# Fourth layer's node phase: another layout of the vector terms, GpSimd arithmetic beside VectorE's, stacked matmul operands

## The edit

In the node phase the weights `u011` and `u101` are reordered on the host so that the summed index is innermost in the products and in `prod1`, and the reduction reads it with unit stride. GpSimd, which had nothing to do in the phase, makes the upper half of `q0`, the parts of `q1` and the two additions of `q1`. `x0` and `a0` stand side by side in `both` and are turned at once; `u011` and `u101` lie in one half of the partitions each, with zeros in the other half, so the turned pair is the stationary operand of all four matmuls. The three matmuls with `lu1` become one with a block-diagonal `lu1`. There are four PSUM banks for the products in place of three, and the turns of the next tile's inputs stand before the last two groups rather than behind them.

```diff
...
@@ -739,14 +739,16 @@
                       (mv[v, o + 2 * V:o + P], io["L3_gnn_wm110"], c_msg * 3 ** -0.5)]
         rest = [(m.u000[:], io["L3_gnn_wu000"].rearrange("(n r) w -> r n w", r=P), c_u0),
                 (m.u110[:], io["L3_gnn_wu110"].rearrange("(n r) w -> r n w", r=P), c_u0 * 3 ** -0.5),
-                (m.u011[:], io["L3_gnn_wu011"], c_u1), (m.u101[:], io["L3_gnn_wu101"], c_u1),
-                (m.lu0[:], io["L3_gnn_lu0"], S ** -0.5), (m.lu1[:], io["L3_gnn_lu1"], V ** -0.5)]
+                (m.u011[0:S, :], io["L3_gnn_wu011"], c_u1), (m.u101[S:P, :], io["L3_gnn_wu101"], c_u1),
+                (m.lu0[0:S, :], io["L3_gnn_lu0"], S ** -0.5)]
+        rest += [(m.lu1[d * V:(d + 1) * V, d * V:(d + 1) * V], io["L3_gnn_lu1"], V ** -0.5) for d in range(3)]
...
+                sp.wait_ge(s["rest_zeroed"], 4)
...
+                nc.vector.memset(m.u011[S:P, :], 0.0).then_inc(s["rest_zeroed"], 1)
+                nc.vector.memset(m.u101[0:S, :], 0.0).then_inc(s["rest_zeroed"], 1)
+                nc.vector.memset(m.lu0[S:P, :], 0.0).then_inc(s["rest_zeroed"], 1)
+                nc.vector.memset(m.lu1[:], 0.0).then_inc(s["rest_zeroed"], 1)
...
-    G, NY1 = (N0 + N1) // 4, 4
+    G, NY1, HU = (N0 + N1) // 4, 4, S // 2
...
         sums, xs, a = sb("sums", [P, TPC, D]), sb("xs", [P, D]), sb("a", [P, D])
-        x_T, a0T = sb("x_T", [S, 4 * P]), sb("a0T", [S, P])
+        both = sb("both", [P, 2 * S])
+        xa_T, x1T = sb("xa_T", [P, P]), sb("x1T", [3 * V, P])
         q0, q1 = sb("q0", [P, S, S]), sb("q1", [P, V, V])
         qT = sb("qT", [P, 4 * P])
         halves, parts, prod1 = [sb(name, shape, 1)[0] for name, shape in
-                                (("halves", [P, 2, D]), ("parts", [P, 3, V, V]), ("prod1", [P, 3, S, V]))]
+                                (("halves", [P, 2, D]), ("parts", [P, 3, V, V]), ("prod1", [P, 3, V, S]))]
         vectors = ctx.enter_context(nc.sbuf_tensor(m.tag + "un_vectors", [P, NT, 3 * V], F32))
-        p_x, p_a, p_out = ps("x"), ps("a"), ps("out")
-        p_y, p_t = [ps(f"y{n}") for n in range(3)], [ps(f"t{n}") for n in range(2)]
-        tt = nc.vector.tensor_tensor
+        p_x, p_out = ps("x"), ps("out")
+        p_y, p_t = [ps(f"y{n}") for n in range(4)], [ps(f"t{n}") for n in range(2)]
+        by_axis = lambda f: f[:, S:D].rearrange("p (d v) -> p d v", d=3)
 
         def turns(eng, body):
 
@@ -1082,14 +1090,16 @@
                 def copy_x(t, b):
 
                     act.wait_ge(s["reduced"], t + 1)
+                    act.wait_ge(s["q1_ready"], t + 1)
+                    act.wait_ge(s["high_ready"], t + 1)
+                    act.wait_ge(s["x_turned"], t + 1)
+                    nc.scalar.copy(both[b][:, 0:S].unsqueeze(1), m.x[:, bass.ds(t, 1), 0:S])
                     nc.scalar.copy(xs[b][:].unsqueeze(1), m.x[:, bass.ds(t, 1), :]).then_inc(s["xs_ready"], 1)
 
                 def copy_turned(t, b):
-                    act.wait_ge(s["x_turned"], t + 1)
-                    nc.scalar.copy(x_T[b][:, 0:P], p_x[0:S, 0:P]).then_inc(s["x_copied"], 1)
-                    nc.scalar.copy(x_T[b][0:V, P:4 * P], p_x[0:V, P:4 * P]).then_inc(s["x_copied"], 1)
-                    act.wait_ge(s["a_turned"], t + 1)
-                    nc.scalar.copy(a0T[b][:], p_a[0:S, 0:P]).then_inc(s["a_turned_copied"], 1)
+                    act.wait_ge(s["x_turned"], t + 1 + 2)
+                    nc.scalar.copy(xa_T[b][:], p_x[:, 0:P])
+                    nc.scalar.copy(x1T[b][:], p_x[0:3 * V, P:2 * P]).then_inc(s["x_copied"], 1)
 
...
@@ -1099,10 +1109,10 @@
 
                         act.wait_ge(s["multiplied"], t * G + n + 1)
                         nc.scalar.copy(qT[n % 2][:], p_t[n % 2][:]).then_inc(s["turned_copied"], 1)
+                        if n == G - 1 and following:
+                            copy_turned(t + 1, following[0])
                     act.wait_ge(s["multiplied"], (t + 1) * G + 2)
                     nc.scalar.copy(m.h[:, bass.ds(t, 1), :], p_out[:, 0:D].unsqueeze(1)).then_inc(s["kept"], 1)
-                    if following:
-                        copy_turned(t + 1, following[0])
 
                 act.sem_inc(s["turned_copied"], 2)
                 act.sem_inc(s["kept"], 1)
...
 
+            @block.gpsimd
+            def _(pool):
+                tt = nc.gpsimd.tensor_tensor
+
+                def outer(t, b):
+
+                    pool.wait_ge(s["xs_ready"], t + 1)
+                    pool.wait_ge(s["a_made"], t + 1 + 2)
+                    pool.wait_ge(s["turned"], t * G + G)
+                    tt(q0[b][:, HU:S, :], xs[b][:, HU:S].unsqueeze(2).to_broadcast([P, HU, S]),
+                       a[b][:, 0:S].unsqueeze(1).to_broadcast([P, HU, S]), ALU.mult).then_inc(s["high_ready"], 1)
+                    tt(parts[:], by_axis(xs[b]).unsqueeze(3).to_broadcast([P, 3, V, V]),
+                       by_axis(a[b]).unsqueeze(2).to_broadcast([P, 3, V, V]), ALU.mult).then_inc(s["part_ready"], 1)
+                    pool.wait_ge(s["part_ready"], t + 1)
+                    tt(q1[b][:], parts[:, 0], parts[:, 1], ALU.add).then_inc(s["half_added"], 1)
+                    pool.wait_ge(s["half_added"], t + 1)
+                    tt(q1[b][:], q1[b][:], parts[:, 2], ALU.add).then_inc(s["q1_ready"], 1)
+                    pool.wait_ge(s["q1_ready"], t + 1 + 2)
+
+                pool.sem_inc(s["q1_ready"], 2)
+                pool.sem_inc(s["high_ready"], 2)
+                outer(0, 0)
+                turns(pool, lambda t, b, following: outer(t + 1, following[0]) if following else None)
+
             @block.tensor
             def _(pe):
                 turn, mm = nc.tensor.transpose, nc.tensor.matmul
@@ -1117,41 +1151,37 @@
                 def turn_inputs(t, b):
                     pe.wait_ge(s["xs_ready"], t + 1)
                     pe.sem_inc(s["pe_turns"], 1)
-                    turn(p_x[0:S, 0:P], xs[b][:, 0:S], m.ident[:])
-                    for d in range(3):
-                        last = turn(p_x[0:V, (1 + d) * P:(2 + d) * P], xs[b][:, S + d * V:S + (d + 1) * V], m.ident[:])
-                    last.then_inc(s["x_turned"], 1)
+
                     pe.wait_ge(s["a_made"], t + 1 + 2)
                     pe.sem_inc(s["pe_turns"], 1)
-                    turn(p_a[0:S, 0:P], a[b][:, 0:S], m.ident[:]).then_inc(s["a_turned"], 1)
+                    turn(p_x[:, 0:P], both[b][:], m.ident[:])
+                    turn(p_x[0:3 * V, P:2 * P], xs[b][:, S:D], m.ident[:]).then_inc(s["x_turned"], 1)
 
                 def for_vectors(t, b, n):
 
-                    pe.wait_ge(s["products"], t * NY1 + (3, 1, 2, 4)[n])
-                    if n == 2:
-                        pe.wait_ge(s["a_turned_copied"], t + 1)
-                    fixed, u = (x_T[b][:, 0:P], m.u011) if n < 2 else (a0T[b][:], m.u101)
-                    mm(p_y[n % 3][:], fixed, u[:, (n % 2) * 512:(n % 2 + 1) * 512], start=True,
+                    pe.wait_ge(s["products"], t * NY1 + n + 1)
+                    u = m.u011 if n < 2 else m.u101
+                    mm(p_y[n][:], xa_T[b][:], u[:, (n % 2) * 512:(n % 2 + 1) * 512], start=True,
                        stop=True).then_inc(s["y_psum"], 1)
 
                 def body(t, b, following):
-                    pe.wait_ge(s["x_copied"], 2 * t + 2)
-                    for n in range(3):
+                    pe.wait_ge(s["x_copied"], t + 1)
+                    for n in range(NY1):
                         for_vectors(t, b, n)
                     pe.wait_ge(s["kept"], t + 1)
-                    for d in range(3):
-                        mm(p_out[:, S + d * V:S + (d + 1) * V], x_T[b][0:V, (d + 1) * P:(d + 2) * P], m.lu1[:],
-                           start=True, stop=True)
-
-                    mm(p_out[:, 0:S], x_T[b][:, 0:P], m.lu0[:], start=True, stop=False)
+                    mm(p_out[:, S:D], x1T[b][:], m.lu1[:], start=True, stop=True)
+
+                    mm(p_out[:, 0:S], xa_T[b][:], m.lu0[:], start=True, stop=False)
 
                     def turn_group(n):
 
                         pe.wait_ge(s["turned_copied"], t * G + n + 1)
                         if n == 0:
-                            pe.wait_ge(s["outer_ready"], 2 * t + 1 + 1)
+                            pe.wait_ge(s["low_ready"], t + 1)
+                        if n == N0 // 8:
+                            pe.wait_ge(s["high_ready"], t + 1 + 2)
                         if n == N0 // 4:
-                            pe.wait_ge(s["outer_ready"], 2 * t + 2 + 1)
+                            pe.wait_ge(s["q1_ready"], t + 1 + 2)
                         q = q0 if n < N0 // 4 else q1
                         for k in range(4):
                             at = (4 * n + k) if q is q0 else (4 * n + k - N0)
@@ -1170,22 +1200,28 @@
                             last = mm(p_out[:, 0:S], qT[n % 2][:, k * P:(k + 1) * P], w, start=False,
                                       stop=(at == N0 + N1 - 1))
                         last.then_inc(s["multiplied"], 1)
```

(71 more changed lines are left out.)

## What the kernel has to compute

```python
agg = jax.ops.segment_sum(msgs, row, num_segments=N)
a0, a1 = _split(agg)                  # (N, 64), (N, 32, 3)
x0, x1 = _split(node_features)
u0, u1 = _tp(x0, x1, a0, a1, wu000, wu011, wu101, wu110)
ud0, ud1 = _lin(x0, x1, lu0, lu1)
return node_features + _merge(u0 + ud0, u1 + ud1)

def _tp(x0, x1, y0, y1, w000, w011, w101, w110):
    out0 = (einsum('eu,ev,uvw->ew', x0, y0, w000)
            + INV_SQRT3 * einsum('euk,evk,uvw->ew', x1, y1, w110)) / sqrt(fan0)
    out1 = (einsum('eu,evk,uvw->ewk', x0, y1, w011)
            + einsum('euk,ev,uvw->ewk', x1, y0, w101)) / sqrt(fan1)
    return out0, out1
```

## Where the time went without the edit

| what | value |
|---|---|
| time, median of 3 | 7902.31 us (7896.22 to 7919.64) |
| profiled execution | 7887.19 us, its span 7885.1 us |
| PE busy | 6322.5 us (80%) |
| DVE busy | 5275.8 us (67%) |
| ACT busy | 2873.6 us (36%) |
| POOL busy | 4214.3 us (53%) |
| last four of the 40 slices: PE | 8, 9, 8, 7 tenths |
| last four slices: DVE | 8, 8, 9, 8 tenths |
| last four slices: POOL | 0 tenths |
| last four slices: granted TensorE clock | 6, 6, 7, 6 tenths |

### Profiler output for the unedited kernel

One profiled execution on the slowest core, in us unless ns is written; L12 is line 12 of the kernel. 1 busy time (PEld: TensorE's weight loads), 2 busy tenths in 40 slices (PEclk: granted clock), 3 DMA queues, 4 the chain that ended last, 5 costly groups with the idle time before them and its releaser, 6 DMA issues. The chain is left out here.

```text
span 7885.1 us, 125489 instructions
## 1 busy us (share of the span) xinstructions
PE 6322.5 (80%) x33129; PEld 4747.5 (60%) x33129; DVE 5275.8 (67%) x11019; ACT 2873.6 (36%) x8145; POOL 4214.3 (53%) x3589
## 2 busy tenths in 40 slices
PE   3999999999958859999978999996555555558987
PEld 2888888888847735555554555554444444447776
DVE  4899999999973366666645666663444444448898
ACT  1566656656613424444423444441111111112222
POOL 1455445545543227777735777771688888860000
PEclk8999999999968979999968999996666666666676
DMA  3333333333326723333322333333566666640000
GB/s 126 79 85 86 82 84 84 85 83 84 85 63 191 192 103 68 68 68 68 68 53 83 71 71 71 71 70 118 100 88 88 89 89 88 89 60 10 10 11 14
DMA packets 528514, 629.85 MB, mean 80 GB/s; under 512 B 143122, under 2 KB 424570, under 8 KB 518690
## 3 DMA queue, kind: packets, MB, share of 16 engines
q0 software_dynamic: 256368, 324.06, 23.2%
q1 hardware_dynamic: 271922, 303.47, 12.5%
HBM read 411.12 MB, written 216.07 MB: 80 GB/s over the span
## 5 line engine op out<-in xcount | busy, mean ns | idle before, releaser
L285 POOL DMA_INDIRECT L_e_xj<-table,L_e_src_cols x1568 | 1597.4, 1019 | 576.0 <-issue 436.9
L942 POOL DMA_INDIRECT by_src<-L_e_message,L_e_index x784 | 1240.4, 1582 | 337.7 <-DMA by_src<-L_e_message,L_e_index 143.9
L386 PE MATMUL L_e_acc<-L_e_feat,L_e_onehot 128*128 128x384 f32 x3136 | 1218.1, 535 | 98.1 <-DVE L_e_feat L347 93.6
L1006 PE MATMUL L_e_mixed<-L_e_same,L_e_weighted 128*120 128x128 f32 x1568 | 385.5, 424 | 696.0 <-DVE L_e_weighted L979 696.0
L386 PEld LDWEIGHTS L_e_acc<-L_e_feat,L_e_onehot 128*128 128x128 f32 x3136 | 608.0, 204 | 548.8 <-issue 266.6
L1582 POOL DMA_INDIRECT L_ae_xj<-src_ext,L_ae_src_cols x784 | 781.4, 997 | 240.0 <-issue 240.0
L1006 PEld LDWEIGHTS L_e_mixed<-L_e_same,L_e_weighted 128*120 128x120 f32 x1568 | 325.8, 301 | 766.2 <-DVE L_e_weighted L979 766.2
L363 PEld LDWEIGHTS L_e_wgt<-L_cl_fc,L_e_hidden 64*128 64x128 f32 x3136 | 502.2, 188 | 322.2 <-issue 318.9
L1578 POOL DMA_INDIRECT L_ae_dst_win<-dst_ext,L_ae_win x196 | 225.3, 1149 | 811.1 <-DMA L_ae_scal<-in_a 742.7
L1907 PEld LDWEIGHTS L_ae_ps_val<-L_al_val_v,L_ae_xT 128*128 128x128 f32 x4704 | 620.2, 195 | 0.0
L363 PE MATMUL L_e_wgt<-L_cl_fc,L_e_hidden 64*128 64x192 f32 x3136 | 618.6, 338 | 0.0
(11 more groups left out here) (356 smaller groups left out, 14292.3 us busy)
## 6 DMA issues: line engine op xcount, KB each, us to landing
slots<-L_ae_stage SPq DMA_DIRECT2D x196, 320.0 KB, 3.0
L_ag_raw<-slots SPq DMA_DIRECT2D x49, 1280.0 KB
L_e_src_row<-in_src_rows SPq DMA_DIRECT2D x196, 256.0 KB, 3.5
L_e_xj<-table,L_e_src_cols POOLq DMA_INDIRECT x1568
L_e_window<-sums SPq DMA_DIRECT2D x196, 75.0 KB, 2.1
L_ae_xj<-src_ext,L_ae_src_cols POOLq DMA_INDIRECT x784
by_src<-L_e_message,L_e_index POOLq DMA_INDIRECT x784, 3.5
sums<-L_ut_tables SPq DMA_DIRECT2D x5, 2000.0 KB, 21.6
```

The lines of the kernel that those rows point to most:

```text
L285: nc.gpsimd.indirect_dma_start(out=xj[b][:, t, :], out_offset=None, in_=table, in_offset=IndirectOffsetOnAxis(ap=src_cols[b][:, t:t + 1], ...
L386: mm = nc.tensor.matmul(acc[b2][:, 0:4 * MID], onehot[j % 2][:, t, :], feat[j % 2][:, t, :, :].rearrange("p k c -> p (k c)"), start=(j % G ...
L942: nc.gpsimd.indirect_dma_start(out=m.by_src[t], out_offset=IndirectOffsetOnAxis(ap=index[b][:, t:t + 1], axis=0), in_=message[b][:, t, :], ...
L1006: mm = nc.tensor.matmul(mixed_ps[b % 2][0:KW, t * P:(t + 1) * P], weighted[b % 2][:, t, :, :].rearrange("p n k -> p (n k)"), same[b % 2][: ...
```

## A guess before measuring

The prediction took VectorE, and in part TensorE at its lower clock, to bound the fourth layer's node phase. Tiles of 31.7 us would fall to 24 to 25; some 7.5 us over 25 tiles, 187 us less, gave 7715 us, range 7610 to 7835.

## Measured

Run time went down by 4.4%.

The kernel took 7553.64 us (7550.92 to 7575.51, 4 runs) against 7899.5 us for the kernel before, run beside it: 0.9563 of the time before, 95% interval 0.9539 to 0.9587, so 346 us less. The profiled execution took 7575.51 us, its span 7573.7 us. From the node phase's first copy of `x` to the layer norm behind it the two traces show 804.8 us (7050.7 to 7855.5) and 457.6 us (7086.5 to 7544.1), 347 us less: the whole gain lies in this phase. The profiled executions themselves differ by 312 us only, as the phase began 36 us later in the one after; over the traces of all kernels here its start lies between 7045 and 7093 us.

What follows compares the result with a forecast made beforehand.

Steps and rivals of the forecast that it cites:

- VectorE bounds the phase, and in part TensorE at its lower clock: Fourth layer's node phase: VectorE busy for 672.7 of 760 us, TensorE's mean granted clock 0.66.
- The sizes of VectorE's terms: Node-phase tile: contiguous reduction 6.6 us in place of 10.6; VectorE left with about 16 us, with gaps 19.
- GpSimd at twice VectorE's times, 16 us and hidden: Node-phase tile: GpSimd's 7168 elements take 16 us at twice VectorE's own times, still hidden; at least 6.1 us.
- TensorE at about 18 us a tile at full clock: Node phase: TensorE's 27.3 us a tile at clock 0.66 become about 18 at full clock, 31 or more at 0.50.
- The tile of 24 to 25 us: Node phase: expected tile time, as VectorE may wait on GpSimd and TensorE still falls to 0.50 at times.
- all three engines passing at 20 us: Node phase: VectorE, TensorE and GpSimd could all get through a tile in 20 us.
- the forecast's own sum: Node phase: from tiles of 31.7 us, some 7.5 us saved over 25 tiles, 187 us less.
- The rival in which VectorE waits out GpSimd: Node phase: VectorE's half product waits out GpSimd's half and parts; tile about 30 us, time 7860 us (chance 0.1).

## Review

### Why the direction was right and the size wrong

**Main cause.** The kernel became 346 us faster because a tile of the node phase went from 31.3 to 17.4 us, and that took two reliefs at once. VectorE's work fell from about 28.4 to 16.4 us a tile: the reduction from 10.59 to 6.55 us, the outer product from 4.42 to 2.29, and 5.8 us of vector parts and additions moved to GpSimd. And TensorE, next in line, stayed at a granted clock of 1.00 (2.4 GHz), where a tile takes it 17.7 us; TensorE is what bounds a steady tile now (the mean of 17.4 us takes in early tiles of 17.0 us, in which VectorE had begun late and still set the pace). With VectorE's relief alone (operands, turns and banks of TensorE as before) the kernel took 7759 us, 144 us less than before, and a tile 24.9 us; with TensorE's part alone 7821 us, 83 us less, and a tile 28.2 us with VectorE full. The sum of the two is 227 us; the other 119 us come only from having both, as each relief by itself runs into the other engine. The lengths of the phase in the traces say the same: 804.8 us before, 643.5 and 728.3 us with one relief, 457.6 us with both.

**VectorE bounds the phase, and in part TensorE at its lower clock: right.** VectorE was busy for 672.7 of 760 us, and most of the rest was waiting for TensorE's products (in total, times, longest); the second line is its vector parts, 3.35 us a tile:

```profile
DVE L_un_prod L1216 <- PE L_un_ps_y L1134: 75.5, 21, 7.9
```

```profile
L1200 DVE TENSOR_TENSOR L_un_parts<-L_un_xs,L_un_a 128x3072 f32<-128x3072 f32 x21 | 70.4, 3350 | 0.0
```

With the changed kernel's reduction made strided again it took 7636 us and a tile 21.3 us; with GpSimd's share back on VectorE it took 7716 us and a tile 24.2 us; in both VectorE was busy for about 35.4 of 36 us in most stretches.

**The sizes of VectorE's terms: right.** A contiguous reduction was put at 6.6 us (measured 6.55), and VectorE's rest at about 16 us (measured 16.7 us busy in 18 us, so about 16.4 in a steady tile of 17.7).

**GpSimd at twice VectorE's times, 16 us and hidden: right, in part by luck.** Measured: 5.59 + 5.36 + 2.37 + 2.37 = 15.7 us. But the half product took 3.61 us where it did not wait for VectorE's; with that the sum is 13.7 us. For the products GpSimd needs 1.6 times VectorE's time (3.61 against 2.29 us, 5.36 against 3.35), for the additions 1.9 times (2.37 against 1.23). The Trainium skill ("GPSIMD Engine Reference", Performance versus the Vector engine) has 4497 ns for an addition of 2048 elements, 2.2 ns per element; the additions of 1024 here agree with 2.3 ns, while the product of 3072 elements took 5.36 us, 1.75 ns per element.

**TensorE at about 18 us a tile at full clock: right by luck.** The forecast took TensorE's busy time before, 27.3 us a tile, times the mean clock. With the old operands, turns and banks kept, one tile wholly at full clock took 20.1 us, some 19 of them busy; the changed ones take 17.7 us. The figure fits only because the change also shortened TensorE's work, for which the forecast had no term.

**The tile of 24 to 25 us: the step that failed, in both of its terms.** The forecast had all three engines passing at 20 us and put 4 to 5 us on top, because VectorE might wait on GpSimd and TensorE would still fall to 0.50 at times. Those 4 to 5 us came to nothing: VectorE's half product took 2.29 us in all tiles but the second (4.22 us), as GpSimd's stood back for it, and the clock was 1.00 in every stretch of 18 us from the second tile on. The 20 us were too high as well: they held 3 us of gaps in VectorE's 16 us, but a steady tile takes 17.7 us, 16.4 us of VectorE's work and 1.1 us of its wait for TensorE. Where TensorE's product matmuls were made to overlap, VectorE set the pace at 17.0 us a tile, busy for 35.39 of 36 us. At the measured 17.7 us in place of 24.2 the forecast's own sum, 31.7 less 17.7 over 25 tiles, gives 350 us; about 105 us of what it missed are the 4.2 us on top, 58 us the 2.3 us within the 20.

**The stacked operands and the earlier turns got no term, and the fall of the clock no cause.** With TensorE's part undone and the rest kept, a tile took 24.9 us, about the forecast's 24 to 25 (the kernel 7759 us against 7715): it had in effect priced the change without its TensorE part. In that run TensorE was busy for 34.8 of 36 us on average and never waited longer than 0.7 us in the steady tiles, and the clock still went between 0.50 and 1.00. Two pieces had to come together for it to fall. With x0 and a0 in separate operands of 64 rows a tile took 18.4 us, with the next tile's inputs turned only behind the last group 18.3 us, both at clock 1.00; with both 23.3 us, at 0.59 to 1.00. So what the change gives here is that a tile no longer starts with turns, a wait of 0.7 us and matmuls of 64 rows one after the other; undoing one of the two left the clock at 1.00. At full clock undoing one of them costs 0.9 to 1.1 us a tile in work or waits, 25 to 29 us of the kernel's time.

**Where VectorE set the pace, a lower clock cost next to nothing.** That the gain comes from TensorE not waiting for VectorE, and so keeping its clock, was tried and fell: with the reduction strided again the clock moved between 0.72 and 1.00, extra matmuls in TensorE's idle time held it at 1.00 behind the phase's start, a tile took 21.3 and 21.05 us, and the times were 7635.9 and 7636.6 us.

**The rival in which VectorE waits out GpSimd: the wait is real, but in steady tiles GpSimd has it.** The rival had VectorE's half product waiting for GpSimd's half product and parts, 30 us a tile. In the trace of the changed kernel the wait exists in both directions. Lines of its timeline:

```profile
7093.05 3.61 POOL L1132 TENSOR_TENSOR L_un_q<-L_un_xs,L_un_a 128x2048 f32<-128x2048 f32 x1 [13.96 <-ACT L_un_xs L1097]
...
7102.07 2.50 POOL L1137 TENSOR_TENSOR L_un_q<-L_un_parts 128x1024 f32<-128x1024 f32 x1
...
7102.38 2.27 DVE L1224 TENSOR_TENSOR L_un_both<-L_un_halves 128x64 f32<-128x64 f32 x1
...
7104.65 2.46 POOL L1139 TENSOR_TENSOR L_un_q<-L_un_q,L_un_parts 128x1024 f32<-128x1024 f32 x1
...
7105.02 4.22 DVE L1232 TENSOR_TENSOR L_un_q<-L_un_xs,L_un_a 128x2048 f32<-128x2048 f32 x1
```

```profile
7314.99 2.29 DVE L1232 TENSOR_TENSOR L_un_q<-L_un_xs,L_un_a 128x2048 f32<-128x2048 f32 x1
...
7315.02 5.74 POOL L1132 TENSOR_TENSOR L_un_q<-L_un_xs,L_un_a 128x2048 f32<-128x2048 f32 x1 [1.73 <-DVE L_un_a L1225]
```

In the first tile GpSimd's half product starts when VectorE's has ended and takes 3.61 us, though VectorE's products, which read one operand from PSUM, run beside it; at 7315 us it starts just behind VectorE's and takes 5.74, longer by 2.1 us, about VectorE's 2.29. At 7102 us VectorE's addition of 64 columns, 0.22 us at the median, takes 2.27 us beside GpSimd's 2.50, and at 7105 us VectorE's half product, started behind GpSimd's second addition, takes 4.22 us: the rival's wait, once. The Trainium skill ("SBUF — State Buffer", Who interferes with whom) says that whoever issues first holds the shared ports and the other waits; the trace agrees. In the steady tiles around 7300 us VectorE starts 0.03 to 0.1 us earlier, so GpSimd pays, and it has the time.

**What stays open.** With separate operands and late turns together (7705 us) the kernel kept the block-diagonal matmul and the fourth bank and still had the low clock, so undoing them is not needed for the fall; what they are worth by themselves was not measured (with them undone too it took 7759 us). Why the two pieces lower the clock only together is not shown beyond what TensorE did ahead of the falls.

### What to carry to other kernels

Add up the work of every engine at its own best rate before pricing a relief: the tile goes to the next engine's time, and if that engine is TensorE, price it at both clocks and ask which of the two the new schedule holds. A part of a change that saves little by itself (here 25 to 29 us each for full operands and early turns) can decide, together with another, the clock of the whole stage, so it needs a term of its own. The work moved to GpSimd took 1.6 to 1.9 times VectorE's time here, and waits besides; it was free because GpSimd was the one who waited and still ended within the tile.

### What the runs showed of the hardware

Matmuls of 64 rows on rows 0 to 63 and on rows 64 to 127 overlapped with nothing asked for but the place of the operands: eight passes of 512 columns took 1.99 us against 3.65 us with 128 rows, half of which met zeros. A tile went from 17.38 to 16.98 us with it, as VectorE then set the pace. The Trainium skill ("TensorEngine Tiling (Array Packing)", Overview) gives up to twice the rate for a contraction of 64; the run agrees with 1.83. Put in the same rows 0 to 63, the matmuls did not overlap (1.98 and 1.88 us for four passes each).

The granted clock fell to 0.50 in tiles in which TensorE's longest wait was 0.7 to 0.8 us and the products' operands had 64 rows, and stayed at 1.00 through waits of 0.7 us on average and 0.9 us at most at the start of each tile where the products' operands had 128 rows.
